# Sums of two weighed neighbour rows: accumulating transfers from GpSimd's queue in place of VectorE additions

## The chip, the cores and the metric

The kernel runs on one core of a Trainium2 chip. The metric is device time in microseconds (us), the median of three runs. Engines are called as the profile calls them: PE (TensorE, matmul and transpose), DVE (VectorE), ACT (ScalarE), POOL (GpSimd), SP (SyncE). Transfers run on 16 DMA engines that all queues share.

## The reference

One graph attention layer over 4096 nodes with 1024 features and 16 heads of 64, then a residual and a layer norm:

```
seq    = x @ W_seq                                  # 4096 x 1024, viewed as (N, 16, 64)
scores = leaky_relu(seq.a1 [i] + seq.a2 [j], 0.2) + (1 - adj) * -65500
attn   = softmax(scores over j)                     # per head
hidden = (attn @ seq per head) @ W_out + b_out
out    = layernorm(x + elu(hidden))
```

adj is 4096 x 4096 of zeros and ones, one in about 512 set, so a row has some 8 neighbours. The output is float32.

## The kernel before

It has three stages. The first projects x by W_seq (PE), finds the neighbours of each row in adj (POOL, DVE, ACT), orders the rows by their number of neighbours and writes seq (each row with its 16 scores behind its 1024 features, 4160 bytes) and a record per row to DRAM. The second handles the rows with too many neighbours. The third, from about 540 us on, is the fused stage `gather_and_finish`, and all of the change lies in it.

The fused stage runs over 32 tiles of 128 rows, one row per partition. Tile i has COUNT[i] slots, one per neighbour: 4, 5, 5, 5, then four tiles of 6, four of 7, five of 8, four of 9, three of 10, three of 11, then 12, 13, 14, 18, and last 4; 271 in all. BASE[i] is the number of slots ahead of tile i. A slot is one gather (L1067): 128 rows of seq into one of the 26 places of the ring `near` in SBUF. Every operation of the stage is in program order on its engine:

- POOL walks one loop with n from 0. In turn n it issues gather n, which from n = 26 on first waits until PE has turned the slot that had this place (`unit_turned`). Before certain gathers it issues, for earlier tiles, the residual (L1073, an indirect transfer that adds rows of x to y), the root of the variance (L1079 and L1083, two tiny operations) and the store of the finished rows (L1087). The three are tied to n by RESIDUAL_LAG, ROOT_LAG and STORE_LAG.
- DVE, for each tile, makes the scores of the next tile once all its slots have landed (L1123 on, in the middle of the present tile), its softmax weights (L1140 to L1144), and weighs each slot: 128 x 1024 numbers times the weight of their head, in place (`weigh`, L1151). It also does the end of older tiles: `add_negative` (L1162), `norm` (L1170, L1172), `shift_by_mean` (L1177).
- PE sums the slots of a tile while it transposes them: `turn` (L1229) multiplies a slot by the identity, 8 pieces of 128 columns, accumulating in PSUM (`accT`). Between the turns it places the projection by W_out of the tile two back (L1260, 48 matmuls of 512 columns and two for the bias) in equal portions. `take_high` (L1239) belongs to the split of the sum in two float16 parts.
- ACT copies accT to float16 (L1293, L1298), makes the exponentials (L1286), reads the projection (L1307, L1308) and normalises (L1313).

To save turns, some slots are summed in pairs before PE turns them: `units(k)` lists what PE turns for a tile with k slots. With k up to 5 the pair is (1, 2); from 6 to 10 there are the pairs (1, 2) and (3, 4); from 11 to 14 again (1, 2) alone; with 18 none. That makes 51 pairs. In a tile of 9 the order is (0), (1, 2), (5), (3, 4), (6), (7), (8); in tiles of 4, 5 or 11 to 14 slot 3 is turned before (1, 2). The sum of a pair is made by DVE in `weigh` at L1157, in the place of the first slot, one slot after the second was weighed; PE waits for `pair_added`.

The functions that the diff touches, with the line numbers of the profile:

Of the kernel before, what the change touches and what calls it, by code (L numbers as in the profile page):

```python
# [6 lines left out]
ALU = mybir.AluOpType  # L7
# [17 lines left out]
RING = 26  # L25
# [890 lines left out]
def units(k):  # L916


    pairs = min((k - 2) // 2, 2) if k <= 10 else int(k <= 14)
    order = [(0,)]  # L920
    for s in range(1, k):
        if s > 2 * pairs:
            order.append((s,))
        if s % 2 and 1 < s <= 2 * pairs + 1:
            order.append((s - 2, s - 1))
    return order


def gather_and_finish(nc, x, stage, w_hi, w_lo, b_out, seq_d, rec_d, out, identf, N, D, NT, KT, ROW):
# [7 lines left out]
    COUNT = [CAPS[T] for T in TILES]  # L937
    SLOTS_ALL = sum(COUNT)
    OWNER = [(i, s) for i in range(NT) for s in range(COUNT[i])]
    BASE = [sum(COUNT[:i]) + 3 * max(i - NT, 0) for i in range(NT + STORE_LAG)]  # L940
# [3 lines left out]
    UNITS = [units(k) for k in COUNT]  # L944
    FIRST_UNIT = [sum(len(u) for u in UNITS[:i]) for i in range(NT + 1)]
    TURNED_AT = {BASE[i] + s: FIRST_UNIT[i] + j + 1 for i in range(NT) for j, u in enumerate(UNITS[i]) for s in u}
    PAIRS = [(i, u) for i in range(NT) for u in UNITS[i] if len(u) == 2]
# [10 lines left out]
    def ring(i, s):  # L958
        return (BASE[i] + s) % RING
# [10 lines left out]
    with ExitStack() as ctx:  # L970
# [6 lines left out]
        def sem(name):  # L977
            return ctx.enter_context(nc.semaphore(name))

        near = sb("near", [P, RING, ROW], F32)  # L980
# [44 lines left out]
        exp_ready = sem("exp_ready")  # L1025
        weight_ready = sem("weight_ready")
        weighted = sem("weighted")
        pair_added = sem("pair_added")
        unit_turned = sem("unit_turned")
        hT_high = sem("hT_high")  # L1030
        high_taken = sem("high_taken")
# [17 lines left out]
        @block.gpsimd  # L1049
        def _(pool):  # L1050
            pool.memset(zero[:, :], 0.0).then_inc(const_made, 1)
            pool.iota(second_i[:, :], pattern=[[0, 1]], base=0, channel_multiplier=-1).then_inc(const_made, 1)
            pool.memset(lift[:, :], W_LIFT * H_LIFT / B_LIFT).then_inc(const_made, 1)
            pool.memset(half[:, :], -0.5).then_inc(const_made, 1)
            pool.memset(tiny[:, :], EPS).then_inc(const_made, 1)
            pool.wait_ge(const_made, 5)

            def own_rows(i):
                return bass.IndirectOffsetOnAxis(ap=rec[:, TILES[i], R_SELF:R_SELF + 1].bitcast(U32), axis=0)

            def neighbour(n):
                i, s = OWNER[n]
                if n < RING:
                    pool.wait_ge(ring_clear, n + 1)
                else:
                    pool.wait_ge(unit_turned, TURNED_AT[n - RING])
                pool.indirect_dma_start(near[:, n % RING, :], None, seq_d,  # L1067
                                        bass.IndirectOffsetOnAxis(ap=rec[:, TILES[i], s:s + 1].bitcast(U32), axis=0),
                                        bounds_check=2 * N - 1, oob_is_err=False).then_inc(near_in[n % RING], 16)

            def residual(i):
                pool.wait_ge(z_read, 2 * CH * (i + 1))
                pool.indirect_dma_start(y[:, i % STAGE, :], None, x, own_rows(i), bounds_check=N - 1,  # L1073
                                        compute_op=ALU.add).then_inc(x_in[i % STAGE], 16)

            def root(i):
                q = i % 4
                pool.wait_ge(y_step, SUMS * i + SUMS)
                pool.tensor_tensor(var[:, q:q + 1], mv[:, q, 1:2], tiny[:, :], ALU.add).then_inc(var_ready, 1)  # L1079
                pool.wait_ge(var_ready, i + 1)  # L1080
                if i >= 4:
                    pool.wait_ge(fin_ready, i - 3)
                pool.tensor_tensor(rstd[:, q:q + 1], var[:, q:q + 1], half[:, :], ALU.pow).then_inc(root_ready, 1)  # L1083

            def store(i):
                pool.wait_ge(fin_ready, i + 1)
                pool.indirect_dma_start(out, own_rows(i), y[:, i % STAGE, :], None,  # L1087
                                        bounds_check=N - 1).then_inc(out_stored[i % STAGE], 16)

            pool.wait_ge(rec_in, 16)  # L1090
            for n in range(RING + LAST):
                for i in range(NT):
                    if n == RING + BASE[i + RESIDUAL_LAG] + 1:
                        residual(i)
                    if n == RING + BASE[i + ROOT_LAG] - 1:
                        root(i)
                    if n == RING + BASE[i + STORE_LAG] - 1:
                        store(i)
                if n < SLOTS_ALL:
                    neighbour(n)  # L1100
            for r in range(STAGE):
                pool.wait_ge(out_stored[r], 16 * len(range(r, NT, STAGE)))

        @block.vector
        def _(dve):
# [41 lines left out]
            def weigh(i, s):  # L1147
                rows = near[:, ring(i, s), 0:D].rearrange("p (h d) -> p h d", h=HEADS)
                if s == 0:
                    dve.wait_ge(weight_ready, 3 * i + 3)  # L1150
                dve.tensor_tensor(rows, rows,  # L1151
                                  weight[:, i % 2, s, :].rearrange("p (h o) -> p h o", o=1).broadcast_to([P, HEADS, DH]),
                                  ALU.mult).then_inc(weighted, 1)
                if (s - 2, s - 1) in UNITS[i]:
                    a, b = near[:, ring(i, s - 2), 0:D], near[:, ring(i, s - 1), 0:D]
                    dve.wait_ge(weighted, BASE[i] + s)
                    dve.tensor_tensor(a, a, b, ALU.add).then_inc(pair_added, 1)  # L1157

            def add_negative(i):
                par, yi = i % 2, y[:, i % STAGE, :]  # L1160
# [57 lines left out]
        @block.tensor  # L1218
        def _(pe):
            def turn(i, j):  # L1220
                par, u = i % 2, UNITS[i][j]
                if j == 0 and i >= 2:
                    pe.wait_ge(hT_low, i - 1)
                if len(u) == 2:
                    pe.wait_ge(pair_added, PAIRS.index((i, u)) + 1)
                else:
                    pe.wait_ge(weighted, BASE[i] + u[0] + 1)
                for c in range(KT):
                    mm = pe.matmul(accT[:, par, c, :], near[:, ring(i, u[0]), c * P:(c + 1) * P], identf[:, :],  # L1229
                                   start=(j == 0 and c % 4 == 0), stop=(j == len(UNITS[i]) - 1), is_transpose=True,  # L1230
                                   skip_group_check=True)
                mm.then_inc(unit_turned, 1)

            def take_high(i):

                par = i % 2
                pe.wait_ge(hT_high, i + 1)
                for c in range(0, KT, 4):
                    mm = pe.matmul(accT[:, par, c:c + 4, :], minus[:, :], hT_hi[:, par, c:c + 4, :],  # L1239
                                   start=False, stop=True, skip_group_check=True)  # L1240
                mm.then_inc(high_taken, 1)

            def project(i, first, last):

                par = i % 2
                for m in range(first, last):
                    c, j = m // PER, m % PER
                    if j == 0:
                        if m == 0:
                            pe.wait_ge(hT_high, i + 1)  # L1250
                            pe.wait_ge(bias_made, 1)
                        if i >= 1:
                            pe.wait_ge(z_read, 2 * CH * (i - 1) + 2 * (c + 1))
                        pe.matmul(z_ps[:, c, :], lift[:, :], b_pair[:, c * 512:(c + 1) * 512], start=True, stop=False)
                    if j == 2 * KT:
                        pe.wait_ge(hT_low, i + 1)
                    k = j // 2 if j < 2 * KT else j - 2 * KT
                    part = w_lo if j < 2 * KT and j % 2 else w_hi
                    rows = hT_hi if j < 2 * KT else hT_lo
                    mm = pe.matmul(z_ps[:, c, :], rows[:, par, k, :], part[:, k, c * 512:(c + 1) * 512],  # L1260
                                   start=False, stop=(j == PER - 1))
                    if j == PER - 1:
                        mm.then_inc(z_done, 1)

            ALL = CH * PER
            for i in range(NT):
                U = len(UNITS[i])
                for j in range(U):
                    if i >= 2:
                        project(i - 2, ALL * j // U, ALL * (j + 1) // U)  # L1270
                    turn(i, j)
                    if j == 1 and i >= 1:
                        take_high(i - 1)
            take_high(NT - 1)
            project(NT - 2, 0, ALL)
            project(NT - 1, 0, ALL)
# [92 lines left out]
```

## Time and profile before

| | us |
|---|---|
| median of 3 runs (lowest 1182.6, highest 1183.75) | 1182.71 |
| profiled execution, own time | 1180.98 |
| its span | 1179.1 |
| fused stage, from about 540 to the end | 640 |

| engine | busy us in the span | share |
|---|---|---|
| PE | 1018.8 | 86% |
| DVE | 892.1 | 76% |
| POOL | 771.9 | 65% |
| PEld (weight loads) | 675.1 | 57% |
| ACT | 409.8 | 35% |

Busy time is instructions alone: the time in which POOL goes from one transfer to the next isn't in it. PE's ends are modelled, so its busy share is no measure of how near its peak it is; its waits are. A share of a stage is read from the slices and windows of that stage, not from the whole span. The share of the DMA engines is the mean over 16 of them of the time in which they had a packet under way. The granted clock of TensorE is given in tenths of 2.4 GHz; 0.5 is 1.2 GHz.

### The profile page before, as it was taken

How to read it: one execution, taken by the hardware profiler on the slowest of the kernel's cores; microseconds unless marked ns; L12 is line 12 of the kernel's file. 1: busy time of each engine (PE TensorE's matmuls, PEld its weight loads, DVE VectorE, ACT ScalarE, POOL GpSimd, SP SyncE). 2: the span in 40 equal slices, each digit the busy share in tenths (PEclk: the TensorE clock that was granted, in tenths of full speed). 3: DMA queues.
4: the chain of work that ended last, by engine and by line, in shares of the span. 5: the costliest groups of instructions: out<-in, count | busy, mean ns of one | idle time of the engine just before them, and what ended most of it. 6: DMA issues, size and time to landing. Idle time of an engine off the chain costs nothing. (4 is left out here: it accounts for less than half of the span.)

```text
span 1179.1 us, 16916 instructions
## 1 busy us (share of the span) xinstructions
PE 1018.8 (86%) x6544; PEld 675.1 (57%) x6544; DVE 892.1 (76%) x1310; ACT 409.8 (35%) x482; POOL 771.9 (65%) x507
## 2 busy tenths in 40 slices
PE   4999998999997903980699999999999999998980
PEld 2466665666664602980455555666666666676630
DVE  6967757777769227953778999999999999996711
ACT  5155645655652130006422333332332222211231
POOL 7829969999990640005745687777788887884114
PEclk9999999999998955995699999999999999999995
DMA  8448996988899927537977999999999999995114
GB/s 351 150 167 312 360 425 257 356 320 325 326 328 312 313 79 251 182 103 223 380 231 207 266 290 296 306 305 316 325 308 333 303 365 330 356 338 139 37 36 142
DMA packets 100897, 316.89 MB, mean 269 GB/s; under 512 B 11063, under 2 KB 44855, under 8 KB 96724
## 3 DMA queue, kind: packets, MB, share of 16 engines
q0 software_dynamic: 49376, 171.59, 44.9%
q1 hardware_dynamic: 41652, 110.45, 27.6%
q10 hardware_dynamic: 9792, 33.82, 7.4%
q8 instruction: 49, 0.80, 0.3%
q14 instruction: 28, 0.23, 0.1%
HBM read 271.52 MB, written 51.97 MB: 274 GB/s over the span
## 5 line engine op out<-in xcount | busy, mean ns | idle before, releaser
L1067 POOL DMA_INDIRECT near<-seq_scratch,rec x271 | 294.7, 1087 | 121.2 <-issue 68.2
L1151 DVE TENSOR_TENSOR near<-near,weight_ps 128x1024 f32<-128x1024 f32 x271 | 317.5, 1215 | 1.1
L253 POOL TENSOR_TENSOR adj_in<-adj_in,number 128x4096 f32<-128x4096 f32 x32 | 283.1, 8923 | 31.0 <-DMA adj_in<-in_adj_dram 31.0
L1229 PE MATMUL accT<-identf,near 128*128 128x128 f32 x1760 | 234.3, 278 | 45.5 <-DVE near L1151 45.5
L1229 PEld LDWEIGHTS accT<-identf,near 128*128 128x128 f32 x1760 | 211.1, 144 | 88.7 <-DVE near L1151 47.3
L529 PE MATMUL seq_ps<-w_hi,xT_hi 128*128 128x352 f16 (+1 forms) x736 | 229.9, 321 | 8.3 <-DVE w_lo L329 7.9
L529 PE MATMUL seq_ps<-w_lo,xT_hi 128*128 128x352 f16 (+1 forms) x736 | 229.8, 321 | 0.0
L1260 PE MATMUL z_ps<-w_out_hi,hT_hi 128*128 128x512 f16 x512 | 194.7, 380 | 0.0
L1260 PE MATMUL z_ps<-w_out_lo,hT_hi 128*128 128x512 f16 x512 | 194.0, 379 | 0.0
L356 DVE MAX8 cand<-adj_in 128x8 f32<-128x1024 f32 x128 | 147.3, 1213 | 22.8 <-POOL adj_in L253 22.5
L532 PE MATMUL seq_ps<-w_hi,xT_lo 128*128 128x352 f16 (+1 forms) x736 | 156.9, 320 | 0.0
L601 ACT ACTIVATE unused<-adj_in 128x4096 bf16<-128x4096 f32 x32 | 115.8, 3619 | 63.6 <-POOL adj_in L253 63.4
L1260 PE MATMUL z_ps<-w_out_hi,hT_lo 128*128 128x512 f16 x512 | 127.6, 381 | 0.0
L529 PEld LDWEIGHTS seq_ps<-w_hi,xT_hi 128*128 128x128 f16 x736 | 72.5, 98 | 51.9 <-DVE w_lo L329 10.8
L1293 ACT ACTIVATE hT_hi<-accT 128x1024 f16<-128x1024 f32 x32 | 32.8, 1024 | 185.9 <-PE accT L1229 185.9
L532 PEld LDWEIGHTS seq_ps<-w_hi,xT_lo 128*128 128x128 f16 x736 | 72.4, 98 | 42.9 <-issue 0.5
L529 PEld LDWEIGHTS seq_ps<-w_lo,xT_hi 128*128 128x128 f16 x736 | 72.5, 98 | 40.6 <-issue 0.3
L1087 POOL DMA_INDIRECT out_dram<-stage,rec x32 | 46.1, 1442 | 65.0 <-ACT stage L1313 57.1
L337 DVE TENSOR_TENSOR xT_lo<-xT_ps,xT_hi 128x1024 f16<-128x1024 f32 x32 | 39.2, 1224 | 63.5 <-ACT xT_hi L595 63.1
L1260 PEld LDWEIGHTS z_ps<-w_out_hi,hT_hi 128*128 128x128 f16 x512 | 50.0, 98 | 56.3 <-issue 14.5
L1260 PEld LDWEIGHTS z_ps<-w_out_hi,hT_lo 128*128 128x128 f16 x512 | 50.3, 98 | 51.0 <-issue 0.6
L1260 PEld LDWEIGHTS z_ps<-w_out_lo,hT_hi 128*128 128x128 f16 x512 | 50.2, 98 | 42.4
(188 smaller groups left out, 1123.3 us busy)
## 6 DMA issues: line engine op xcount, KB each, us to landing
adj_in<-in_adj_dram SPq DMA_DIRECT2D x32, 2048.0 KB, 9.2
seq_scratch<-blank SPq DMA_DIRECT2D x32, 520.0 KB, 12.4
xin<-in_x_dram ACTq DMA_DIRECT2D x32, 512.0 KB, 9.7
values<-seq_scratch SPq DMA_DIRECT2D x4, 4096.0 KB, 15.0
seq_scratch<-seq ACTq DMA_DIRECT2D x28, 520.0 KB, 8.8
near<-seq_scratch,rec POOLq DMA_INDIRECT x271, 6.4
stage<-in_L_gnn_W_seq_dram SPq DMA_DIRECT2D x8, 512.0 KB, 10.7
stage<-in_L_gnn_W_out_dram SPq DMA_DIRECT2D x1, 4096.0 KB, 25.7
```

What stands on the lines that cost most here:

```text
L253: pool.tensor_tensor(adj_in[:, t % ADJS, :], adj_in[:, t % ADJS, :], number[:, :], ALU.mult).then_inc(is_numbered, 1)
L337: dve.tensor_tensor(xT_lo[:, buf, :, :].rearrange("p (b k) i -> p b k i", b=2), xT_ps[:, :, :, :], xT_hi[:, buf, :, :].rearrange("p (b k) ...
L356: mx = dve.max(cand[:, 0, 8 * q:8 * (q + 1)], adj_in[:, t % ADJS, q * QN:(q + 1) * QN])
L529: pe.matmul(seq_ps[:, par, c, 0:width], xT_hi[:, buf, k, :], part[:, k, c * width:(c + 1) * width], start=(k == 0 and part is w_hi), stop= ...
L532: mm = pe.matmul(seq_ps[:, par, c, 0:width], xT_lo[:, buf, k, :], w_hi[:, k, c * width:(c + 1) * width], start=False, stop=(k == KT - 1))
L601: act.activation(unused[:, :], adj_in[:, t % ADJS, :], ACT.Sign, accum_out=degree[:, t:t + 1]).then_inc(summed, 1)
L1067: pool.indirect_dma_start(near[:, n % RING, :], None, seq_d, bass.IndirectOffsetOnAxis(ap=rec[:, TILES[i], s:s + 1].bitcast(U32), axis=0), ...
L1087: pool.indirect_dma_start(out, own_rows(i), y[:, i % STAGE, :], None, bounds_check=N - 1).then_inc(out_stored[i % STAGE], 16)
L1151: dve.tensor_tensor(rows, rows, weight[:, i % 2, s, :].rearrange("p (h o) -> p h o", o=1).broadcast_to([P, HEADS, DH]), ALU.mult).then_inc ...
L1229: mm = pe.matmul(accT[:, par, c, :], near[:, ring(i, u[0]), c * P:(c + 1) * P], identf[:, :], start=(j == 0 and c % 4 == 0), stop=(j == le ...
L1260: mm = pe.matmul(z_ps[:, c, :], rows[:, par, k, :], part[:, k, c * 512:(c + 1) * 512], start=False, stop=(j == PER - 1))
L1293: act.activation(hT_hi[:, par, :, :], accT[:, par, :, :], ACT.Copy, scale=H_LIFT).then_inc(hT_high, 1)
```

## The change

The 51 sums are no longer made by DVE. `add_pair` on POOL issues, for each pair, one transfer from SBUF to SBUF which adds the second slot's 128 x 1024 numbers to the first slot's place. It waits until the second slot has been weighed. It is put into POOL's loop ahead of the gather of turn n = max(26 + BASE[i] + u[0] - 4, BASE[i] + COUNT[i] + 1); behind the store and the root of older tiles with the same n. The single semaphore of the sums becomes six, used in turn, each counting 16 per transfer, and PE waits for them.

```diff
-        pair_added = sem("pair_added")
+        pair_added = [sem(f"pair_added{r}") for r in range(6)]
...
+            def add_pair(i, u):
+                a, b = near[:, ring(i, u[0]), 0:D], near[:, ring(i, u[1]), 0:D]
+                pool.wait_ge(weighted, BASE[i] + u[1] + 1)
+                pool.dma_start(a, b, accum_op=ALU.add).then_inc(pair_added[PAIRS.index((i, u)) % 6], 16)
...
             for n in range(RING + LAST):
                 for i in range(NT):
+                    for u in UNITS[i]:
+                        if len(u) == 2 and n == max(RING + BASE[i] + u[0] - 4, BASE[i] + COUNT[i] + 1):
+                            add_pair(i, u)
                     if n == RING + BASE[i + RESIDUAL_LAG] + 1:
                         residual(i)
...
                                   ALU.mult).then_inc(weighted, 1)
-                if (s - 2, s - 1) in UNITS[i]:
-                    a, b = near[:, ring(i, s - 2), 0:D], near[:, ring(i, s - 1), 0:D]
-                    dve.wait_ge(weighted, BASE[i] + s)
-                    dve.tensor_tensor(a, a, b, ALU.add).then_inc(pair_added, 1)
...
                 if len(u) == 2:
-                    pe.wait_ge(pair_added, PAIRS.index((i, u)) + 1)
+                    m = PAIRS.index((i, u))
+                    pe.wait_ge(pair_added[m % 6], 16 * (m // 6 + 1))
```

## Rows read from the trace of the kernel before

**Rows 1.** The page: the busy tenths in 40 equal slices of the span.

```profile
PE   4999998999997903980699999999999999998980
...
DVE  6967757777769227953778999999999999996711
...
POOL 7829969999990640005745687777788887884114
...
DMA  8448996988899927537977999999999999995114
```

**Rows 2.** PE's waits in the whole run, one line: total us, times, longest.

```profile
PE accT L1229 <- DVE near L1151: 45.5, 5, 28.0
```

**Rows 3.** Windows: length, busy us (x instructions) of PE, PEld, DVE, ACT, POOL; clock, DMA share, GB/s.

```profile
560.00:580.00 20.00, 10.46 (x45) 9.13 (x46) 14.01 (x22) 10.75 (x13) 15.45 (x15) 0.50 1.00 376
640.00:1072.00 432.00, 429.97 (x2634) 275.70 (x2632) 404.07 (x562) 126.01 (x187) 337.01 (x312) 1.00 0.96 314
820.00:1072.00 252.00, 249.97 (x1588) 167.66 (x1587) 234.21 (x317) 66.73 (x99) 202.50 (x188) 1.00 0.97 330
...
1084.00:1096.00 12.00, 12.00 (x87) 9.16 (x86) 11.93 (x15) 0.00 (x0) 2.41 (x1) 1.00 0.28 44
1103.00:1108.00 5.00, 5.00 (x40) 4.08 (x39) 4.93 (x6) 0.00 (x0) 1.82 (x3) 1.00 0.26 105
```

**Rows 4.** POOL's waits from 545 to 640, from 640 to 817, and from 817 to 1072.

```profile
POOL near L1067 <- PE accT L1229: 18.8, 7, 5.5
...
POOL near L1067 <- PE accT L1229: 18.2, 13, 4.1
...
POOL near L1067 <- PE accT L1229: 6.0, 20, 0.3
```

**Rows 5.** Timelines (start, us): PE and POOL near 570, POOL, DVE, PE near 1071, DVE later.

```profile
561.73 3.67 PE L1229 MATMUL accT<-identf,near 128*128 128x128 f32 x16 [4.67 <-DVE near L1151]
...
577.80 2.93 PE L1229 MATMUL accT<-identf,near 128*128 128x128 f32 x16
...
571.74 0.99 POOL L1067 DMA_INDIRECT near<-seq_scratch,rec  x1 [0.30 <-issue]
...
1070.80 0.99 POOL L1067 DMA_INDIRECT near<-seq_scratch,rec  x1 [0.30 <-issue]
...
1071.47 0.53 DVE L1123 TENSOR_TENSOR score<-near,offset 128x176 f32<-128x176 f32 x2 [9.29 <-DMA near<-seq_scratch,rec]
...
1074.97 1.97 PE L1229 MATMUL accT<-identf,near 128*128 128x128 f32 x8 [5.00 <-DVE near L1151]
...
1103.13 3.48 DVE L1151 TENSOR_TENSOR near<-near,weight_ps 128x1024 f32<-128x1024 f32 x3
```

**Rows 6.** The line of DVE's sums: ns minimum/median/maximum, first and last start.

```profile
L1157 DVE TENSOR_TENSOR near<-near x51: 1212/1217/1231, 561.6 to 1110.4; 128x1024 f32<-128x1024 f32 x51
```

**Rows 7.** From 640 to 1072: landing of gathers; residual with landing; store.

```profile
DMA to landing us min/median/max: 4.3/6.6/8.5
...
L1073 POOL DMA_INDIRECT stage<-in_x_dram,rec x24: 1555/1570/1709, 649.6 to 1058.6; - x24
...
DMA to landing us min/median/max: 6.5/7.3/9.0
...
L1087 POOL DMA_INDIRECT out_dram<-stage,rec x23: 1024/1899/2009, 659.8 to 1052.8; - x23
```

**Rows 8.** Windows from 540 us for the gathers (L1067), then for the weighing (L1151).

```profile
540.00:640.00 100.00, 57.01 (x54) 0.80 0.84 274
...
540.00:820.00 280.00, 150.41 (x136) 0.93 0.90 285
...
540.00:1060.00 520.00, 285.74 (x262) 0.96 0.94 308
...
540.00:820.00 280.00, 136.66 (x116) 0.93 0.90 285
...
540.00:1060.00 520.00, 286.41 (x245) 0.96 0.94 308
```

## The prediction

> **What bounds the kernel now.** The page first [rows 1]: in the slices from the middle on PE, DVE, POOL and DMA all show 9 or nearly so. The fused stage has no single idle partner, so each must be looked at for itself.
>
> PE: in the whole stage its turns wait for DVE 5 times, 45.5 us [rows 2]. The longest, 28.0, is the start of the stage; three more stand ahead of the timeline's 577.80 and the fifth, 5.00, at 1074.97 [rows 5]. Between them is none, and PE is busy 429.97 of the 432 us from 640 to 1072 [rows 3]. So faster sums on DVE would be handed to nobody in that stretch.
>
> POOL: its gathers take 0.99 us and each has 0.30 us ahead of it in which nothing is waited for [rows 5], so a back-to-back POOL shows about 0.8 busy. 337 of 432 us and 202.5 of 252 us [rows 3] are just that. Waits of POOL [rows 4]: from 640 to 817 us it waited 18.2 us, 13 times, for PE to free a ring place; from 817 us to its last gather all 20 waits together are 6.0 us and the longest is 0.3 us, the normal gap. So for the last 255 us of gathering POOL never had anything to wait for: it sets the pace, PE beside it by near equality. The proof of who is late stands at the end: the last gather is issued at 1070.80, and DVE, which needs all 18 slots of the next tile, stands 9.29 us until they land, and PE 5.00 us behind it [rows 5].
>
> Transfers: the share of the 16 DMA engines is 0.96 from 640 and 0.97 from 820 to 1072, at 314 and 330 GB/s [rows 3]. The densest stretch is 376 GB/s at share 1.00, made of gathers alone.
>
> **What is removed.** 51 DVE additions of 1218 ns, 62.1 us [rows 6]. PE waits for none of them after 580 us, so I count 0 gained. If DVE were the bound, its whole price would be the gain; that is a rival below.
>
> **What is added: POOL's time.** 51 accumulating transfers, each issued by POOL. The trace has no direct transfer of POOL's, so bounds: a gather, 0.99 + 0.30 = 1.29 us; a store, up to 2.0 + 0.30 = 2.3 us; the nearest in kind is the residual's accumulating one, 1.57 + 0.30 = 1.87 us [rows 5, 7]. I take 1.87. Nothing below zero: no POOL instruction goes. Where do they fall? The pair that begins with slot u of tile i is issued at turn 26 + BASE(i) + u - 4 of the gather loop, and 50 of the 51 stand before the last gather. By 640 us POOL has issued 54 gathers [rows 8]; 41 adds stand behind that, the first at turn 56. From there to the last gather POOL can absorb what it truly waited: 18.2 less 13 x 0.3 is 14.3 us. 41 x 1.87 - 14.3 = +62 us; with 1.29 it is +39, with 2.3 +80. The 9 adds before that cost 16.8 us against 16.7 us of true waiting there (18.8 less 7 x 0.3, [rows 4]), so they are even.
>
> The wait itself: an add wants slot u+1 weighed, that is, DVE not more than 20 slots behind the count of gathers. It is 20 behind at 820 us and 17 at 1060 [rows 8]. POOL will be later than today, so I price this wait at 0; gone, it would cost what POOL is ahead of DVE, and then POOL isn't the bound. Behind the add in POOL's queue stand the gathers (DVE's scores wait for them), the root (DVE's shift), the residual (DVE's add_negative) and the store; all are later by the same time.
>
> **What is added: the transfers.** In quiet stretches one residual is alone on the engines: 0.28 x 12 us = 3.36 us of all 16, where a store of the same 512 KB is 0.26 x 5 = 1.3 us, and a gather in the dense stretch 20/15.5 = 1.29 us [rows 3]. The accumulate costs about two and a half plain ones. Three ways to the sum over 640 to 1072 us:
> Share: today 0.96 x 432 = 415 us busy; with 41 x 3.36 = 138 it is 553, +121 us even at share 1.00.
> Share with the accumulate priced as two reads of 524 KB (an addition must fetch both operands) at 376 GB/s, 2.79 us: 415 + 114 = 529, +97.
> Bytes: 314 x 432 = 135.6 MB, 12.6 MB for the second read of the 24 residuals and 41 x 1.049 = 43.0 MB make 191.2 MB; at 376 GB/s that is 509 us, +77.
> At the rate at which gathers could be issued at all (532 KB in 1.29 us, 412 GB/s) it would be 464 us, +32: the floor.
> All but the floor are over POOL's +62, so the transfers become the bound, with POOL filling their queue. I take +80, near the count by bytes, for the share of 0.96 holds engines waiting for a first packet, and these gaps close in a full queue.
>
> The Trainium skill (Collectives: The Full Stack, "The bandwidth ceiling: the fold count") says that a reduce in the DMA path is slower because it reads two sources, and would be half as fast as a copy. By that an add is 2 x 1.29 = 2.6 us of the engines, and the stretch +89 us by share; the quiet residual at 3.36 is above it, the first packets' latency included.
>
> **The start.** Tile 0's pair was added at 561.6 [rows 6]. Now its add stands before gather 23, issued at 571.74 [rows 5]. With a landing of 7.3 us, the residual's median [rows 7], it is there at 579.0, where PE had it in the group of 561.73. Tile 1's pair comes 1.87 + 4 x 1.29 later, issued at 578.8, landed at 586.1; PE took it in the group at 577.80. That is +8.3 us for PE, and tiles 2 to 5 are PE's to pace, so it stays: +8. Its cover, POOL's early waits, I have used above. At the other end, tile 31's add waits for the third slot of the last row of [rows 5], weighed at 1106.6, and holds one store and one root; DVE's shift there would be 1 or 2 us later, while PE still has two projections to do, so 0.
>
> **Sum.** Own time of the profiled execution 1181.0 + 80 + 8 = 1269 us. The median of the timed runs is 1.7 us over the profiled one: 1271; I say 1270.
>
> **Rivals.**
> A, POOL's issue alone: the transfers pack closer, and only POOL's time counts. +39 to +62, and +8: 1228 to 1251. For it: POOL's idle gaps are exact and its queue unbroken. Against: share 0.97 already.
> B, lockstep: PE waits for an add's landing, and the gather four turns later waits for PE. From the second add of a tile to that gather POOL has 1.87 + 4 x 1.29 + 1.87 (a residual) = 8.9 us of its own; landing is 6.5 to 9.0 us today and PE needs about 1 us more. If queues push the landing to 14 us, each of 17 two-pair tiles after 640 us loses 6 us, +104 over A's upper end: about 1355; a smaller rise of the landing gives what lies between. For it: two accumulates of 2.8 to 3.4 us each stand within four turns. Against: POOL slower by a fifth also gives each landing more time.
> C, the other side: DVE is the true bound, busy 404 of 432 us, and PE's lack of waits is an effect of its modelled ends. Then up to 41 x 1.22 = 50 us go: 1131 to 1175. It decides if a POOL transfer costs under 14.3/41 = 0.35 us and the transfers hide. Against: no POOL row is that short, and the 9.29 us at 1071 is DVE waiting for POOL.
> D, nothing moves, since the same equality holds everywhere: 1181 to 1185. It needs both additions hidden; no row speaks for it.
>
> **Chances.** Forecast (transfers bound, 1252 to 1312) 0.62; A 0.18; B and anything over 1312 0.15; C 0.03; D 0.02. The range of 8 in 10 cuts 1 in 10 on each side: 1228 to 1325. A measurement of this kernel tells 0.2% from no change. Faster 0.03, same 0.02, slower 0.95.
>
> **What would show it.** Right: the share at 0.98 or more through 600 to 1150 us; the new POOL transfers near 1.6 us; gathers landing later than 6.6 us; last gather near 1155 us instead of 1070.8; PE with waits of 2 to 5 us for a pair in each tile; DVE idle some 25% waiting for gathers. If the share falls to 0.85 while POOL is unbroken, A holds. If POOL waits for PE again by several us at each second pair, B. Wrong altogether: POOL's gathers ending by 1075 us.

## The result, and the profile after

The changed kernel takes 1238.12 us (median of 4, 1230.02 to 1241.92) where the kernel before takes 1182.65: the ratio is 1.046, with a 95% interval from 1.043 to 1.049. It is slower by 55 us. The profiled execution took 1235.68 us, 54.7 more than that of before. The prediction said 1270, with a range from 1228 to 1325: the side was right and the time lies in the range, but the likeliest number was 32 us too high. The time is also outside the 1252 to 1312 that the forecast's own case was given; it lies within rival A's 1228 to 1251.

The page of the changed kernel, the slices as in [rows 1]:

```profile
span 1233.0 us, 16916 instructions
...
PE   3999998999979419912999899999898899998980
...
DVE  6977757777786059624677777777777779886701
...
POOL 7839979999953700037567776777767677773113
...
DMA  8458988899999483559899999999999999994214
```

DVE went from 9 to 7 in the slices of the fused stage, PE shows 8 in places, and only DMA has an unbroken row of 9. Windows up to the last gather, and after it (columns as in [rows 3]):

```profile
640.00:1118.99 478.99, 446.41 (x2671) 277.69 (x2668) 364.47 (x527) 129.50 (x190) 350.36 (x357) 0.99 1.03 332
...
1119.00:1233.00 114.00, 72.11 (x408) 43.76 (x406) 49.99 (x72) 28.21 (x38) 24.77 (x30) 0.83 0.29 76
```

The DMA share is 1.03 (over 1 where two packets of one engine overlap), against 0.96 in [rows 3]. The last gather is issued at 1118.99 instead of 1070.80 [rows 5], 48.2 us later; the end after it is 5.7 us longer (114.0 against 108.3 of the span).

The waits up to the last gather, total us, times, longest, and the line of the new transfers in the whole run, as in [rows 7]; then the landing of the gathers from 640 us on:

```profile
DVE stage L1166 <- DMA stage<-in_x_dram,rec: 55.1, 19, 4.4
...
POOL near L1067 <- PE accT L1234: 48.7, 34, 3.5
...
PE accT L1234 <- DMA near<-near: 32.5, 25, 2.3
...
L1074 POOL DMA_DIRECT2D near<-near x51: 940/994/1032, 571.2 to 1156.2; - x51
...
DMA to landing us min/median/max: 4.7/8.2/10.6
...
DMA to landing us min/median/max: 5.2/7.9/10.2
```

A new transfer costs POOL 0.99 us, as much as a gather, not the residual's 1.57. PE now waits for its landing (8.2 us), and POOL waits for PE: 48.7 us where it was 24.1 over the same part of the run before. So POOL is not unbroken, which speaks against its issue time as the sole cause. One tile of 9 slots in POOL's timeline shows both: two sums, and a gather that stands 3.27 us; the next sum comes 20.85 us after the first, where before it was 18.07 between two roots in tiles of 9 (840.00 and 858.07).

```profile
862.15 0.99 POOL L1074 DMA_DIRECT2D near<-near  x1
...
867.98 0.95 POOL L1074 DMA_DIRECT2D near<-near  x1
...
879.42 0.99 POOL L1067 DMA_INDIRECT near<-seq_scratch,rec  x1 [3.27 <-PE accT L1234]
...
883.00 0.99 POOL L1074 DMA_DIRECT2D near<-near  x1
```

Of the signs that the prediction named, the share (0.98 or more) and the later landing (7.9 us for 6.6) are there; a transfer costs POOL 0.99 us and not 1.6, the last gather is at 1119 and not 1155, PE's waits for a pair were to be 2 to 5 us and are 1.3 us on average and at most 2.3, and DVE waits for the residuals (55.1 us) rather than for gathers.

### The profile page after: what moved, and what is told of

It reads as the page before. It is cut to its first block and busy times, and to the rows that moved or that the text cites. A ratio compares the mean times of both kernels' runs of the same rounds, so it can differ in the third digit from the quotient of the medians.

```text
span 1233.0 us, 16916 instructions
## 1 busy us (share of the span) xinstructions
PE 1028.4 (83%) x6544; PEld 673.2 (55%) x6544; DVE 837.5 (68%) x1259; ACT 411.2 (33%) x482; POOL 786.3 (64%) x558
## 5 line engine op out<-in xcount | busy, mean ns | idle before, releaser
L1067 POOL DMA_INDIRECT near<-seq_scratch,rec x271 | 280.4, 1035 | 152.4 <-issue 74.4
L1234 PEld LDWEIGHTS accT<-identf,near 128*128 128x128 f32 x1760 | 208.5, 144 | 139.6 <-DMA near<-near 65.4
L1166 DVE SCALAR_TENSOR_TENSOR stage<-stage 128x1024 f32<-128x1024 f32 x32 | 39.2, 1224 | 88.4 <-DMA stage<-in_x_dram,rec 88.4
```

What stands on the lines that cost most here:

```text
L1067: pool.indirect_dma_start(near[:, n % RING, :], None, seq_d, bass.IndirectOffsetOnAxis(ap=rec[:, TILES[i], s:s + 1].bitcast(U32), axis=0), ...
L1166: dve.scalar_tensor_tensor(yi, e[:, par, :], 1.0, yi, ALU.min, ALU.add).then_inc(y_step, 1)
```

## The experiments

Three readings were open, and the expectations call them by these letters. T: the DMA engines are full, and what an accumulate takes of them is the cost. P: POOL's issue time. L: a landing now stands between DVE, PE and the ring, and PE and POOL wait for one another.

**No sums at all**, in the kernel before: the second slot of a pair is left out of the result. What did DVE's additions cost?

```diff
-                if (s - 2, s - 1) in UNITS[i]:
-                    ...
-                    dve.tensor_tensor(a, a, b, ALU.add).then_inc(pair_added, 1)
...
-                if len(u) == 2:
-                    pe.wait_ge(pair_added, PAIRS.index((i, u)) + 1)
-                else:
-                    pe.wait_ge(weighted, BASE[i] + u[0] + 1)
+                pe.wait_ge(weighted, BASE[i] + u[-1] + 1)
```

> The kernel before with the 51 sums left out altogether (PE turns only the first slot of a pair, once both are weighed). If DVE was the bound before, some 50 us go: about 1135. If DVE was off the path, as predicted, and nothing else follows from its sums: 1180 to 1184. A third reading: in the kernel before, POOL's own instructions were longer than in the changed kernel (gathers 1095 ns on average against 1039, stores 1526 against 1034, 640 us to the last gather), as if DVE's sums had held them up. Then POOL wins about 25 us of its own time here, and as PE is nearly as late, 5 to 15 us are seen: 1168 to 1178.

Measured 1175.15 us against 1181.36, ratio 0.995 (0.992 to 0.997). POOL's waits and its gathers and stores from 640 us to the last gather, in this kernel (count, busy us, mean ns, idle before):

```profile
POOL near L1067 <- PE accT L1222: 47.3, 40, 4.9
...
L1067 POOL DMA_INDIRECT near<-seq_scratch,rec x216 | 228.9, 1060 | 105.3 <-issue 58.0 <-PE accT L1222 47.3
...
L1087 POOL DMA_INDIRECT out_dram<-stage,rec x23 | 24.1, 1049 | 7.0 <-issue 7.0
```

The same two lines of the kernel before:

```profile
L1067 POOL DMA_INDIRECT near<-seq_scratch,rec x216 | 236.7, 1096 | 79.8 <-issue 55.4 <-PE accT L1229 24.1 <-ACT stage L1307 0.3
...
L1087 POOL DMA_INDIRECT out_dram<-stage,rec x23 | 35.1, 1526 | 7.0 <-issue 7.0
```

So the third reading holds in that with DVE's sums gone POOL's instructions are shorter. But POOL only waits longer for PE (47.3 us for 24.1), and the last gather comes at 1071.41, as before. The little that is won lies behind it (the end takes 105.5 us instead of 108.3). DVE wasn't the bound, and POOL wasn't either.

**Less work for PE**, in both kernels: the 16 matmuls per tile with the low half of W_out are left out.

```diff
-                    part = w_lo if j < 2 * KT and j % 2 else w_hi
+                    if j < 2 * KT and j % 2:
+                        continue
+                    part = w_hi
```

> The kernel before with the same third of PE's projection left out. In the run without sums POOL waited 47 us for PE and the last gather still came at 1071.41, as before: so PE, not POOL, was the pace of the kernel before. If so and POOL is just behind it (14 us of true waiting after 640 us, 17 before), the last gather comes 15 to 30 us earlier and the end 5 to 10 us shorter: 1140 to 1162. If POOL was the pace from 820 us on, as the prediction read it, the last gather comes 0 to 15 us earlier: 1158 to 1178.

> The changed kernel with a third of PE's projection left out (the 16 matmuls of 48 per tile with the low half of W_out), 3.4 us of PE per tile. Theory T: PE isn't the pace, so the last gather stays within 5 us of 1119 us and only the end after it gets shorter, by 5 to 10 us: 1222 to 1235. Theory L: PE would turn a landed sum sooner, POOL would wait less, 1195 to 1215.

The kernel before goes to 1142.12 us (ratio 0.966, 0.961 to 0.972), its last gather from 1070.80 to 1049.52. The changed kernel goes to 1222.37, and its last gather stays: 1121.93 against 1118.99. Before, PE was the pace, with others close behind: 78 us of its work went (429.97 to 351.71 busy) and 21 came back, and then POOL hardly waits for it (7.5 us in 16 waits, of which 0.3 us each is the normal gap). In the changed kernel PE is not the pace. Windows of the two, in this order:

```profile
640.00:1049.52 409.52, 351.71 (x2198) 229.33 (x2198) 397.47 (x557) 120.47 (x179) 327.53 (x305) 1.00 0.97 324
```

```profile
640.00:1121.93 481.93, 389.44 (x2253) 254.72 (x2251) 358.14 (x518) 127.49 (x187) 347.46 (x353) 0.92 1.02 326
```

PE idles 92 of 482 us in the second and nothing is won; the DMA share stays at 1.02. With PE out of the way the same change costs 80 us (1142.12 to 1222.37), not 55.

**Fewer bytes, then plain bytes**, with every instruction and wait of the changed kernel kept.

```diff
-                a, b = near[:, ring(i, u[0]), 0:D], near[:, ring(i, u[1]), 0:D]
+                a, b = near[:, ring(i, u[0]), 0:16], near[:, ring(i, u[1]), 0:16]
```

> The changed kernel with each accumulating transfer cut to 16 of 1024 columns (the rest of the sum is left out): same POOL instructions, same waits, 1/64 of the bytes. Theory T (the DMA engines are full, and the added 2.6 us each are the cost): the cost goes except for the start, 1180 to 1195. Theory L (what costs is that a landing stands between DVE, PE and the ring): a landing still takes 5 to 6 us, so most of it stays, 1215 to 1235. Theory P (POOL's issue time): 1225 to 1238.

```diff
-                pool.dma_start(a, b, accum_op=ALU.add).then_inc(pair_added[PAIRS.index((i, u)) % 6], 16)
+                pool.dma_start(a, b).then_inc(pair_added[PAIRS.index((i, u)) % 6], 16)
```

> The changed kernel with plain transfers of the same size in place of the accumulating ones (the second slot overwrites the first instead of being added). Theory T: each costs 1.3 us of the 16 engines instead of 2.6, a tile of 9 needs 18.1 us of them where PE needs 18.0, so 1185 to 1200. Theory L: landing 7 instead of 8.2 us, 1215 to 1230. Theory P: 1235 to 1240.

Small: 1192.95 us (1.010, 1.008 to 1.013). Plain copies: 1202.56 (1.018, 1.013 to 1.022). Of the 63 us between no sums (1175) and the changed kernel (1238), 17.8 are there with 8 KB per transfer, 9.6 come with 512 KB plain, and 35.6 with the accumulation of the same bytes. P alone is out. (By the ratios to the kernel before, timed beside each, the three parts are 19, 9 and 34 us.) The 17.8 fit what POOL could absorb: in the kernel without sums it truly waited 47.3 less 40 x 0.3, 35 us after 640 us, and 41 x 1.29 is 53. The copies' line, whole run, shows that they were also cheaper to issue, 0.60 us, so up to 16 of the 35.6 us (41 x 0.39) could be POOL's:

```profile
L1074 POOL DMA_DIRECT2D near<-near x51: 562/602/637, 569.7 to 1124.8; - x51
```

**The transfers without the dependence.** Into two scratch buffers, at the same turns; PE and the ring don't wait for them. POOL issues one only when the one before the last has landed, and the traces show no idle time ahead of them.

```diff
+                if m >= 2:
+                    pool.wait_ge(extra_done[m % 2], 16 * (m // 2))
+                pool.dma_start(extra[m % 2], w_hi[:, 0:2, :].rearrange("p k d -> p (k d)").bitcast(F32)[:, 0:1024], accum_op=ALU.add).then_inc(extra_done[m % 2], 16)
```

> The kernel before, sums on DVE as they were, and beside them 51 accumulating transfers of 512 KB into a scratch buffer, issued by POOL at the changed kernel's turns, for which neither PE nor the ring waits. Theory T (full DMA engines): the same bytes as in the changed kernel, so the last gather comes about 45 us later than before all the same, without the start's delay: 1220 to 1232. Theory L (a landing between DVE, PE and ring): no landing stands there, so only POOL's own time counts, 41 x 1.29 less the 14 us it can absorb: 1195 to 1222.

> As the run with extra accumulating transfers into a scratch buffer, but with DVE's sums left out too (a pair's second slot isn't summed). So POOL, DVE and the transfers do what they do in the changed kernel, and only the dependence is gone: PE and the ring don't wait for a landing. If the 16 us between that run's last gather (1102.6) and the changed kernel's (1119) are the dependence: 1205 to 1222. If they come from something that went with DVE's sums: 1232 to 1240.

> The kernel before with 51 accumulating transfers of 16 columns (8 KB) into a scratch buffer, for which nobody waits: POOL's issue time alone. 41 x 1.29 us come after 640 us and 14 can be absorbed. If POOL's time were on the path, as the prediction's rival A has it: +39 us, 1215 to 1222. If PE is the pace and the small-sum run's +12 us held mostly POOL's time: 1188 to 1196. If POOL absorbs it all: 1180 to 1184.

With DVE's sums kept: 1218.80 us (1.031, 1.026 to 1.037). Without them: 1216.27 (1.029, 1.027 to 1.032). With 16 columns and DVE's sums kept: 1206.80 (1.022, 1.020 to 1.024). The first two have the last gather at 1102.63 and 1102.74, though POOL has 19 us less of its own work in the second (351.50 us busy against 370.74). The first alone decides nothing: its time fits the expectation of L (1195 to 1222) and misses that of T (1220 to 1232), and POOL is as good as unbroken in it. In the second POOL truly waits for PE, 28.9 less 30 x 0.3, 20 us, so something else sets that time. POOL's waits and the windows of the two:

```profile
POOL near L1071 <- PE accT L1247: 16.0, 31, 2.4
...
640.00:1102.63 462.63, 439.41 (x2634) 276.93 (x2633) 405.48 (x561) 125.86 (x187) 370.74 (x353) 0.99 1.04 341
```

```profile
POOL near L1071 <- PE accT L1240: 28.9, 30, 6.3
...
640.00:1102.74 462.74, 441.62 (x2634) 279.29 (x2632) 357.88 (x519) 125.57 (x187) 351.50 (x354) 0.98 1.04 341
...
DMA to landing us min/median/max: 7.1/14.8/20.0
```

Share 1.04 and 341 GB/s in both, and in the second a gather takes 14.8 us to land: a queue that is full for good. This is T with POOL's issue time in it: the last gather 32 us later than before. How much of the 32 is issue time was not run by itself; the changed kernel with 16 columns, where the dependence stands too, has its last gather only 9 us later than before, which leaves at least 23 us to the bytes:

```profile
1079.79 1.07 POOL L1067 DMA_INDIRECT near<-seq_scratch,rec  x1 [0.30 <-issue]
```

What the changed kernel has beyond the second run, 1102.74 to 1118.99, and 1216.27 to 1238.12 in time, is the dependence: 16 and 22 us (20 by the ratios), the late start of PE included. There the gathers land in 7.9 us: POOL is held by PE, and the queue doesn't get as deep. The third run says that POOL's issue time isn't free either where DVE's sums are still made: its last gather is 19 us later and the whole 26 us longer with hardly any bytes, between the readings of its expectation (1188 to 1196 and 1215 to 1222), and POOL truly waits for PE only 6 us in it (12.8 less 24 x 0.3).

**The turn of the sums**, two earlier and two later.

```diff
-                        if len(u) == 2 and n == max(RING + BASE[i] + u[0] - 4, BASE[i] + COUNT[i] + 1):
+                        if len(u) == 2 and n == max(RING + BASE[i] + u[0] - 6, BASE[i] + COUNT[i] + 1):
```

> The changed kernel with the accumulating transfers issued two turns of POOL's loop earlier (n - 6 in place of n - 4), so that each has 2.6 us more before the gather that needs its place. Theory T: the bytes are the same, 1230 to 1242. Theory L: the waits of POOL for PE (3 us per tile) shrink or go, 1195 to 1215, unless POOL now waits for DVE's weighing by as much. Theory P: unchanged.

> The changed kernel with the transfers issued two turns later (n - 2 in place of n - 4), so 2.6 us less before the gather that needs the place. The earlier turn gave 6 us back. Theory T alone: 1232 to 1242, nothing more. With the dependence as a second part: every two-pair tile's gather waits longer for PE, 1245 to 1290.

Earlier: 1231.69 us (1.042, 1.038 to 1.047). Later (- 2 in place of - 4): 1375.51 (1.165, 1.160 to 1.169). The waits and the window of the later one:

```profile
POOL near L1067 <- PE accT L1234: 202.0, 65, 8.6
...
PE accT L1234 <- DMA near<-near: 125.4, 34, 6.3
...
640.00:1271.43 631.43, 507.50 (x2750) 309.33 (x2751) 375.45 (x547) 134.56 (x199) 353.36 (x367) 0.89 0.90 259
```

Now the share is 0.90 and nothing is full: gather n waits for PE, PE for a sum issued just ahead of n. With the turn of the change this loop costs 16 us, two turns later 137 us more. The expectation of at most 1290 was far too low. Two turns earlier, POOL trades it for another wait: 25.1 us for DVE's weighing ahead of the sums, where it was 1.2. The last gather comes only 1.1 us earlier (1117.88), and the 6 us between the medians are within the intervals.

**The start.** The sums of tiles 0 and 1 are left to DVE.

```diff
-                        if len(u) == 2 and n == max(RING + BASE[i] + u[0] - 4, BASE[i] + COUNT[i] + 1):
+                        if i >= 2 and len(u) == 2 and n == max(RING + BASE[i] + u[0] - 4, BASE[i] + COUNT[i] + 1):
...
+                if i < 2 and (s - 2, s - 1) in UNITS[i]:
+                    a, b = near[:, ring(i, s - 2), 0:D], near[:, ring(i, s - 1), 0:D]
+                    dve.wait_ge(weighted, BASE[i] + s)
+                    dve.tensor_tensor(a, a, b, ALU.add).then_inc(dve_added, 1)
```

> The changed kernel with the sums of the first two tiles left to DVE, the other 49 as transfers. If the start costs what was predicted (PE waits until POOL has issued 23 gathers ahead of the first sum), it gives back 8 to 10 us: 1228 to 1231. If the delay at the start is absorbed later, because the full DMA engines set the end anyway: 1235 to 1240.

Measured 1236.48 us (1.046, 1.039 to 1.052). PE's timeline, first in the changed kernel, then in this one:

```profile
579.30 4.89 PE L1234 MATMUL accT<-identf,near 128*128 128x128 f32 x24 [15.74 <-DMA near<-near]
...
585.63 1.96 PE L1234 MATMUL accT<-identf,near 128*128 128x128 f32 x16 [1.01 <-DMA near<-near]
```

```profile
577.12 2.88 PE L1241 MATMUL accT<-identf,near 128*128 128x128 f32 x16
```

PE turns tile 1's pair 8 us earlier, and nothing of it is seen at the end (last gather 1124.00). The intervals leave room for some 8 us, so this is a strong hint, not a proof, that the delay is absorbed.

**A try at a better kernel.** If PE is the pace before, fewer turns should help: a second pair in the tiles of 5.

```diff
-    pairs = min((k - 2) // 2, 2) if k <= 10 else int(k <= 14)
+    pairs = min((k - 1) // 2 if k == 5 else (k - 2) // 2, 2) if k <= 10 else int(k <= 14)
...
+    if k == 5:
+        order.append((3, 4))
```

> The kernel before with a second pair, (3, 4), in the three tiles of 5 slots, its sum on DVE: three turns fewer for PE, at 0.88 us each from matmul to matmul, and three sums more for DVE, which has room there (16.4 of 20 us busy from 600 to 620). The light-PE run says that PE is the pace: 2 to 3 us less, 1178 to 1181. If DVE or the gathers are the pace in the early tiles: no change.

Measured 1183.14 us against 1180.95, ratio 1.0005 (0.998 to 1.003): no change, as the second reading of the expectation has it. The 2 to 3 us of the first aren't there, the last gather is even 3 us later (1073.88), and only a smaller gain could hide in the interval. These tiles lie ahead of the stretch in which PE was shown to be the pace. Nothing that was run computes the whole in less time than the kernel before.

## Why the prediction was right or wrong

*PE doesn't wait for DVE, so its faster sums give nothing.* Nearly right: without them the time falls by 6 us (0.3 to 0.8%), of 62 removed, and the last gather doesn't move.

*"For the last 255 us POOL never had anything to wait for: it sets the pace."* Wrong. POOL unbroken was true, but PE was unbroken too, and [rows 4, 5] can't tell which of two equal partners leads. The 9.29 us that DVE stood for the last gathers were called the proof; without the sums DVE still stands 8.1 us there, in a kernel in which POOL waits 47.3 us for PE:

```profile
1070.89 0.53 DVE L1123 TENSOR_TENSOR score<-near,offset 128x176 f32<-128x176 f32 x2 [8.10 <-DMA near<-seq_scratch,rec]
```

With POOL's work cut the last gather stayed, with PE's work cut it came 21 us earlier. So the room that POOL had was larger than the 14.3 us counted: without DVE's sums it is 35.

*An issue costs POOL 1.87 us.* Mis-sized: 0.99 + 0.30, the lower bound. *"Nothing below zero: no POOL instruction goes."* Wrong: none goes, but they get shorter. Over 640 us to the last gather, gathers are at 1039 ns for 1096 and stores at 1034 for 1526 in the changed kernel, some 24 us in all.

*The transfers become the bound.* Right for the larger part: the share is 1.03, and less work for PE changes nothing up to the last gather. But with the same bytes and no dependence the last gather comes 16 us earlier, so they are not the whole bound. *The size, +80 us*: this is the term that failed. It stood on 376 GB/s, the rate at share 1.00 in a stretch of [rows 3] where POOL issued gathers at its own pace. In a queue that is truly full the engines landed 341 GB/s, and with the second reads of 66 accumulating transfers (34.6 MB in 462.7 us, 75 GB/s) it is 416, an estimate that counts a second read like a first. That is near the sum which the prediction called the floor, 412 GB/s and +32, and the run with free transfers shows 32 us; but 412 was only the rate at which POOL can issue gathers, and some of the 32 may be issue time, so that the two agree is in part chance. By this estimate the engines were not full at share 1.00 and 376 GB/s, and the share of 0.96 before held more room than the prediction allowed. Nor was a gather's 20/15.5 = 1.29 us the engines' time: it is POOL's interval between two gathers, and 532 KB at 376 GB/s take 1.42.

*Rival B, lockstep.* It was given as an alternative; it is the second part of the result, 16 us up to the last gather and about 22 in all. Its sum had the right shape (8.9 us of POOL's own against a landing and PE's 1 us), and the run with the sums two turns later, which shortens POOL's part, shows how steep it is. The wait also fits a landing that stayed at 8 us, where without it a gather took 14.8.

*Rival A, 1228 to 1251.* The measured time falls in it, but not for its reason: POOL has real waits (48.7 less 34 x 0.3, 38 us), and 35.6 of the 63 us go when the transfer only copies, of which at most 16 are POOL's.

*The start, +8.* PE's delay was right to half a microsecond (579.0 and 586.1 forecast, 579.30 and 585.63 seen), in part by luck: the sums were issued 0.5 and 1.3 us earlier than forecast and landed some 0.8 us slower. Its effect on the end most likely wasn't: with PE early again the end didn't move.

*The end, 0.* It is 5.7 us longer. 1.0 us is that DVE starts the scores behind its wait for the last gathers 1.7 us after the last gather's issue, where it was 0.7 (1071.47 and 1070.80 before):

```profile
1120.70 0.53 DVE L1131 TENSOR_TENSOR score<-near,offset 128x176 f32<-128x176 f32 x2 [11.01 <-DMA near<-seq_scratch,rec]
```

The rest is open; the runs with free transfers have an end of 113 to 114 us too.

So +80 and +8 stood where the profiled executions show 32 us of full engines and issue time, 16 us of dependence and 6 us at the end. The first term was too high by more than the missing ones; that the sum still fell within the range is in part two errors of opposite sign.

## What to carry to other kernels

Where several engines were unbroken beside one another here, the profile didn't say who led; taking work from one of them did. Work moved to a transfer is priced by three things, the issuing engine's time, the bytes that the engines move (an accumulate cost 20 to 36 us more here than a copy of the same size), and the landing, if someone must wait for it; here they were worth about 18, 45 and, among these, 22 us, with up to 16 us of the 45 perhaps issue time. Put a transfer that feeds a ring's release well ahead of the turn that needs it: two turns fewer cost 137 us. Two turns more gave nothing sure, for then its own input wasn't ready.

## What was not expected of the hardware

POOL's instructions are held up by DVE's operations with two SBUF operands (the sums at L1157 and `add_negative`). In the kernel before, timelines of DVE and POOL from 837 us on:

```profile
837.57 1.22 DVE L1162 SCALAR_TENSOR_TENSOR stage<-stage 128x1024 f32<-128x1024 f32 x1
...
839.84 1.22 DVE L1157 TENSOR_TENSOR near<-near 128x1024 f32<-128x1024 f32 x1
```

```profile
837.79 1.90 POOL L1087 DMA_INDIRECT out_dram<-stage,rec  x1 [0.30 <-issue]
...
840.00 1.49 POOL L1083 TENSOR_TENSOR rstd<-var,half 128x1 f32<-128x1 f32 x1
```

The store that starts under one DVE operation takes 1.90 us, and 1.03 where there is none; the power that starts under a sum takes 1.49, and 0.57 otherwise. Each ends as if it had begun about when DVE's operation ended (838.79 and 841.06). The weighing (L1151), one of whose operands is in PSUM, doesn't do this: between 640 and 1060 us, in the same kernel, the gathers that start under a sum or `add_negative` take 1.55 us on average (34 of them), those that start under a weighing 1.00 (126). The Trainium skill (SBUF — State Buffer, "Who interferes with whom") says that a DVE instruction with two SBUF inputs contends with a GpSimd instruction that reads SBUF; the trace agrees.

A direct accumulate from SBUF to SBUF is issued in 0.99 us, a direct copy of the same size in 0.60, and an indirect accumulate, the residual, in 1.57 to 1.59 (medians before and after).
